# One-hot selectors of a two-layer graph network kernel made per couple of units instead of per group of eight edge tiles

## The chip, the cores and the metric

The kernel runs on one core of a Trainium2 chip. The metric is the device time of one execution in microseconds: the median of three runs, with the lowest and the highest beside it. The profile is one further execution, taken by the hardware profiler. Engines are named PE (TensorE), DVE (VectorE), ACT (ScalarE), POOL (GpSimd) and SP (SyncE, which here only starts DMAs).

## The reference

There are 3125 nodes with 128 features and 53125 edges, sorted by destination node. Cut to what matters:

```python
# layer 0: relational graph layer, 8 bases, 32 relations
coef = w_comp[etype]                                  # edges x 8
msg = sum(x[src] @ weight[b] * coef[:, b:b+1] for b in range(8)) * edge_weight
x1 = layernorm(x + relu(segment_sum(msg, dst) + bias0))
# layer 1: residual MLP with batch norm over all nodes
neigh = segment_sum(x1[src] + edge_attr, dst)
h = ((1 + eps) * x1 + neigh) @ W1 + b1                # nodes x 256
out = layernorm(x1 + relu(batchnorm(h)) @ W2 + b2)
```

## The kernel before

**Tiles, units, couples, groups.** The edges lie in 416 tiles of 128. Two tiles are a unit (208), two units a couple (104), four units a group of eight tiles (52), two groups a pair (26). Destinations are sorted, so a unit's destinations lie in a window of 20 nodes: the first tile of a unit reaches over the first 20 of them (`WIDTHS[0]`), the second over 15 (`WIDTHS[1]`).

**The main loop.** For each tile, POOL gathers the 128 source rows of x with an indirect DMA (line 716) into a ring of 16 units. SP loads the edge attributes, a group at a time, into two buffers (line 561). PE sums each unit over its edges: line 999 multiplies the gathered rows with `weighted` (for each edge the one-hot of its place in the window times its 8 coefficients), and line 1005 the attributes with `hot` (the one-hot alone). Both go to one of three PSUM banks, one for each couple. DVE adds a unit's 9 x 20 columns to `sums` in SBUF (line 1509).

**Counts.** In the same loop PE builds an adjacency of counts for layer 1: `counts_of_unit` (line 1020) multiplies `low_hot` (source number modulo 128, line 1385) with `key_hot` (source number divided by 128, and the place in the window, line 1388). DVE makes these key one-hots in `keys_hot`, two of each for a unit, into a ring of six units. ACT copies the counts from PSUM to the adjacency ring (lines 800 to 804), DVE adds the shared column (line 1479), SP stores each pair to DRAM (line 568), and ACT zeroes the other half of the ring (line 778). Counts run at 9/8 of the pace of the sums (`counted`).

**Layer 1 inside the loop.** As soon as 512 nodes have their sums, PE multiplies them with the bases (line 1029), and their norm and split follow on DVE (lines 1401 to 1437). Planned runs of products of x1 with stored counts follow on PE (line 1053, `RUNS`), added by DVE at line 1463 (`add_block`); a run's two banks are free again when that add is done. What is left of this work comes behind the loop.

**The one-hots of the change.** `places_hot(g, s)` (line 1297) makes `hot` for a group with two instructions, of 4 x 20 and 4 x 15 elements, and `weight_hot(g, s)` (line 1307) makes `weighted` from it with two, of 4 x 8 x 20 and 4 x 8 x 15 elements. Both tensors have two buffers of a group. Groups 0 and 1 are made ahead of the loop (lines 1371 to 1373), and group g + 2 at the end of the odd couple that ends group g (lines 1535 to 1537). PE waits for `select_ready` at the first unit of a group (line 994), and SP for the same semaphore where it loads stored counts over coefficients that were used up (lines 593 and 612).

**What sets the order.** Each engine runs its own list, in order. An iteration w of DVE is: load of register values (line 1482, every second couple; a load for the shared columns with it, once a group; line 1451 where a run is to be added), wait for the sums of couple w, the two adds of line 1509, the key one-hots, the add of a run, the shared columns, pieces of norm and split, and in odd couples the one-hots of group g + 2:

```python
for c in range(min(U, counted(2 * w - 2) + KEYRING), min(U, counted(2 * w) + KEYRING)):
    keys_hot(c)
...
if w % 2 == 1 and g + 2 < GROUPS:
    places_hot(g + 2, g)
    weight_hot(g + 2, g)
```

SP's list has the store of a pair ahead of the attribute loads that follow it, so a late shared column holds them up. PE's list for a unit is: the sums, one or two units of counts, then pieces of layer 1.

Of the kernel before, what the change touches and what calls it, by code (L numbers as in the profile page):

```python
# [9 lines left out]
ALU = mybir.AluOpType  # L10
# [5 lines left out]
P = 128  # L16
# [4 lines left out]
GROUP = 8  # L21
UNIT = 2
RING = 4
PAIR = 2
KEYRING = 6
# [9 lines left out]
def gnn_resnorm_kernel(nc, x, src, dst, edge_attr, etype, norm, weight, w_comp, bias0,  # L35
# [13 lines left out]
    B = weight.shape[0]  # L49
# [5 lines left out]
    U = T // UNIT  # L55
    GU = GROUP // UNIT
    COUPLES = U // 2
# [37 lines left out]
    def counted(u):  # L95
        return max(0, min(U, 9 * (u + 1) // 8))
# [76 lines left out]
    with ExitStack() as ctx:  # L173
# [12 lines left out]
        def weighted_tiles(s, i):  # L186
            lo = s * HALF * B * sum(WIDTHS) + i * HALF * B * WIDTHS[0]
            return weighted_flat[:, lo:lo + HALF * B * WIDTHS[i]].rearrange("p (t b n) -> p t b n", b=B, n=WIDTHS[i])
# [87 lines left out]
        def hot_tiles(s, i):  # L276
            lo = s * HALF * sum(WIDTHS) + i * HALF * WIDTHS[0]
            return hot_flat[:, lo:lo + HALF * WIDTHS[i]].rearrange("p (t n) -> p t n", n=WIDTHS[i])
# [243 lines left out]
        def _(sp):  # L522
# [32 lines left out]
            with sp.If(wide < 1):  # L555
# [33 lines left out]
                def load_run(n):  # L589
                    w, b, first, last, place, step = RUNS[n]  # L590
                    stored(b)
                    if place >= NEARS + FARS:
                        sp.wait_ge(select_ready, (place - NEARS - FARS + 1) * FREE_COEF)
                    else:
                        chunks = 3 if place >= NEARS else last - first
                        sp.wait_ge(x1_back, chunks)
                        sp.wait_ge(parts_ready, chunks)
                    if run_uses(n):
                        sp.wait_ge(nbr_mm, run_uses(n)[-1] + 1)
                    sp.dma_start(run_buffer(n), counts_of(b, first * CT, last * CT)).then_inc(run_in[place], 16)  # L600
# [4 lines left out]
                def load_last(b):  # L605
                    place = LOAD_ORDER.index(b)
                    stored(b)
                    if place < 4:
                        sp.wait_ge(x1_back, LOOPED)
                        sp.wait_ge(parts_ready, LOOPED)  # L610
                    elif place < 6:
                        sp.wait_ge(select_ready, GROUPS)
                        sp.wait_ge(nbr_mm, last_use(range(NEARS + FARS, NEARS + FARS + COEFS)))
                    elif place < 8:
                        sp.wait_ge(nbr_mm, last_use(range(NEARS + FARS)))
                    elif place == 12:
                        sp.wait_ge(counts_mm, U)
                    else:
                        sp.wait_ge(sums_mm, COUPLES)
                    sp.dma_start(last_buffer(b), counts_of(b, LAST_RUNS[b][1], HIGHS)).then_inc(last_in[place], 16)  # L620
# [299 lines left out]
        def _(pe):  # L920
# [64 lines left out]
            def narrow_sums():  # L985
# [3 lines left out]
                def sums_of_unit(u):  # L989
                    g, s, w = u // GU, u // GU % 2, u // 2  # L990
                    pe.wait_ge(gather_in[u % RU], (u // RU + 1) * 16 * UNIT)
                    if u % GU == 0:
                        pe.wait_ge(attrs_in[s], (g // 2 + (2 if g + 1 == GROUPS else 1)) * 16)
                        pe.wait_ge(select_ready, g + 1)
                    if u % 2 == 0 and w >= 3:
                        pe.wait_ge(added, 2 * (w - 2))
                    ps = unit_psum(u)
# [219 lines left out]
        def _(dve):  # L1217
# [73 lines left out]
                    norm_t[:, c * 32:(c + 1) * 32].unsqueeze(2).to_broadcast([P, 32, B]),  # L1291
                    ALU.mult).then_inc(coef_ready, 1)

            def places_hot(g, s):

                for i, n in enumerate(WIDTHS):
                    last = nc.vector.tensor_tensor(
                        hot_tiles(s % 2, i),
                        rel_t[:, g * GROUP + i:(g + 1) * GROUP:UNIT].unsqueeze(2).to_broadcast([P, HALF, n]),
                        iota_win[:, 0:n].unsqueeze(1).to_broadcast([P, HALF, n]), ALU.is_equal)  # L1300
                last.then_inc(hot_ready, 1)

            def weight_hot(g, s):

                dve.wait_ge(hot_ready, g + 1)
                for i, n in enumerate(WIDTHS):
                    last = nc.vector.tensor_tensor(  # L1307
                        weighted_tiles(s % 2, i), hot_tiles(s % 2, i).unsqueeze(2).to_broadcast([P, HALF, B, n]),
                        coef[:, g * GROUP + i:(g + 1) * GROUP:UNIT, :].unsqueeze(3).to_broadcast([P, HALF, B, n]),
                        ALU.mult)  # L1310
                last.then_inc(select_ready, 1)

# [55 lines left out]
                    coefficients((k - 3) // 2)  # L1368
            coefficients(STEPS - 1)
            dve.wait_ge(coef_ready, 1)  # L1370
            for g in range(2):
                places_hot(g, g)
                weight_hot(g, g)
            dve.wait_ge(coef_ready, STEPS)
            dve.wait_ge(zeroed, 2)

# [89 lines left out]
            def narrow_sums():  # L1466
# [20 lines left out]
                for w in range(COUPLES):  # L1487
# [16 lines left out]
                    for j in range(2):  # L1504
# [2 lines left out]
                        if u:  # L1507
                            dve.wait_ge(added, u)
                        nc.vector.tensor_tensor(window, unit_psum(u), window, ALU.add).then_inc(added, 1)  # L1509
                    for c in range(min(U, counted(2 * w - 2) + KEYRING), min(U, counted(2 * w) + KEYRING)):  # L1510
                        keys_hot(c)
                    if w - 1 in RUN_AT:
                        n = RUN_AT[w - 1]
                        dve.wait_ge(added, 2 * w + 2)
# [17 lines left out]
                        mask_last(rel_t, key_t)  # L1532
                    if w == FIRST[0] // 2 + 12:
                        zero_rest_parts()
                    if w % 2 == 1 and g + 2 < GROUPS:
                        places_hot(g + 2, g)
                        weight_hot(g + 2, g)
                dve.wait_ge(added, U)
                if COUPLES - 1 in RUN_AT:
                    add_block(NRUNS - 1, run_bank(NRUNS - 1), block_bases(RUNS[-1][1]))  # L1540
# [173 lines left out]
```

## Time and profile before

| | us |
|---|---|
| median of 3 runs (lowest, highest) | 646.81 (646.38, 647.44) |
| the profiled execution | 649.65 |
| its span, first to last instruction | 647.7 |
| mean granted TensorE clock, share of full | 0.873 |

The span is cut by time, from its start: until 43 us the edge lists are turned and the coefficients made; from 43 to 560 the main loop runs; behind it come the rest of layer 1, the hidden layer and the output. Busy times are shares of a stretch; an engine's idle time is put down to what ended it, and "issue" is idle time that nothing in the profile explains. Idle time of an engine that is not the bound costs nothing.

### The profile page before, as it was taken

How to read it: one execution, taken by the hardware profiler on the slowest of the kernel's cores; microseconds unless marked ns; L12 is line 12 of the kernel's file. 1: busy time of each engine (PE TensorE's matmuls, PEld its weight loads, DVE VectorE, ACT ScalarE, POOL GpSimd, SP SyncE). 2: the span in 40 equal slices, each digit the busy share in tenths (PEclk: the TensorE clock that was granted, in tenths of full speed). 3: DMA queues.
4: the chain of work that ended last, by engine and by line, in shares of the span. 5: the costliest groups of instructions: out<-in, count | busy, mean ns of one | idle time of the engine just before them, and what ended most of it. 6: DMA issues, size and time to landing. Idle time of an engine off the chain costs nothing.

```text
span 647.7 us, 13295 instructions
## 1 busy us (share of the span) xinstructions
PE 532.5 (82%) x3971; PEld 451.8 (70%) x3971; DVE 493.8 (76%) x1866; ACT 294.5 (45%) x672; POOL 414.1 (64%) x434
## 2 busy tenths in 40 slices
PE   4778678897958957869897979869989889999893
PEld 2458567777948756767776866758877769778573
DVE  6998887879978888878788787579878745265357
ACT  9826555555654347255545524552545100000374
POOL 6777777777777777777777777777777775000000
PEclk9978787798768998899978979876989969999997
DMA  5424646665676667366667847584666956930003
GB/s 128 120 52 115 171 142 173 193 178 153 171 212 197 192 181 198 101 209 180 214 190 223 238 136 232 177 261 138 192 222 192 276 140 198 341 137 3 2 2 100
DMA packets 96491, 108.21 MB, mean 167 GB/s; under 512 B 10773, under 2 KB 80390, under 8 KB 96418
## 3 DMA queue, kind: packets, MB, share of 16 engines
q1 hardware_dynamic: 80354, 79.25, 40.4%
q0 software_dynamic: 13312, 27.29, 15.5%
q10 hardware_dynamic: 2752, 0.79, 0.6%
q8 instruction: 34, 0.56, 0.4%
q14 instruction: 39, 0.32, 0.2%
HBM read 81.73 MB, written 25.56 MB: 166 GB/s over the span
## 4 chain that ended last, share of the span: by engine, by line
DVE 37%; PE 37%; issue 9%; DVEq 6%; DMA 6%; ACT 4%; SPq 1%; ACTq 0%
PE psum L1053 10%; DVE etype_hot L1388 8%; PE psum L999 8%; DVE sums_flat L1509 6%; DVE etype_hot L1385 5%; PE psum L1029 5%; PE psum L1005 5%; PE psum L1020 4%; DVE adj_flat L1479 4%; DMA adjacency<-adj_flat 4%; DVE weighted L1307 3%; DVEq L1451 2%; DVE adj_flat L1283 1%; ACT adj_flat L778 1%; PE psum L1183 1%
## 5 line engine op out<-in xcount | busy, mean ns | idle before, releaser
L716 POOL DMA_INDIRECT gathered_flat<-in_x_dram,src_i x416 | 411.9, 990 | 129.7 <-issue 122.2
L999 PE MATMUL psum<-weighted,gathered_flat 128*128 128x160 f32 (+1 forms) x832 | 163.5, 327 | 31.8 <-DMA attrs<-in_edge_attr_dram 13.3
L999 PEld LDWEIGHTS psum<-weighted,gathered_flat 128*128 128x128 f32 x832 | 144.8, 224 | 43.9 <-issue 42.2
L778 ACT ACTIVATE adj_flat<-zero_col 128x450 f16<-128x450 f32 x208 | 108.8, 582 | 109.0 <-DMA adjacency<-adj_flat 98.4
L1388 DVE TENSOR_SCALAR etype_hot<-iota_key,key_t 128x300 f16<-128x300 f16 (+1 forms) x416 | 136.2, 330 | 0.0
L1020 PE MATMUL psum<-etype_hot 128*128 128x300 f16 (+2 forms) x624 | 111.4, 298 | 24.4 <-ACT adj_flat L804 16.1
L1005 PEld LDWEIGHTS psum<-hot,attrs 128*128 128x128 f32 x832 | 129.4, 222 | 0.0
L1509 DVE TENSOR_TENSOR sums_flat<-psum,sums_flat 128x180 f32 x208 | 71.7, 345 | 74.3 <-PE psum L1005 39.9
L1005 PE MATMUL psum<-hot,attrs 128*128 128x20 f32 (+1 forms) x832 | 124.7, 267 | 0.0
L804 ACT ACTIVATE adj_flat<-psum 128x475 f32 x182 | 107.6, 591 | 0.4 <-issue 0.4
L1385 DVE TENSOR_SCALAR etype_hot<-iota_key,gathered_flat 128x128 f16<-128x128 f16 x416 | 105.9, 255 | 0.2
L1020 PEld LDWEIGHTS psum<-etype_hot 128*128 128x128 f16 x624 | 69.1, 133 | 37.5 <-DVE etype_hot L1388 15.0
L802 ACT ACTIVATE gathered_flat<-psum 128x25 f16<-128x25 f32 x182 | 35.0, 192 | 122.0 <-PE psum L1020 100.5
L1053 PE MATMUL psum<-sums_flat 128*128 128x264 f16 x594 | 78.6, 292 | 11.7 <-DVE sums_flat L1463 11.7
L1053 PEld LDWEIGHTS psum<-sums_flat 128*128 128x128 bf16 x594 | 60.7, 104 | 26.1 <-issue 14.1
L1307 DVE TENSOR_TENSOR weighted<-hot,coef 128x640 f32<-128x640 f32 x104 | 72.7, 740 | 1.8
L1479 DVE TENSOR_TENSOR adj_flat<-gathered_flat,adj_flat 128x25 f16 x182 | 47.8, 265 | 21.4 <-DVE adj_flat L1479 16.9
L1463 DVE TENSOR_TENSOR sums_flat<-psum,sums_flat 128x132 f32 x130 | 38.1, 293 | 22.5 <-DVE sums_flat L1463 6.0
L1029 PE MATMUL psum<-sums_flat,gathered_flat 128*128 128x512 f32 (+1 forms) x112 | 46.7, 550 | 2.2 <-DVE sums_flat L1463 2.2
L1053 PE MATMUL psum<-coef,sums_flat 128*128 128x264 f16 x294 | 39.8, 289 | 9.3 <-DVE sums_flat L1463 9.1
L1053 PEld LDWEIGHTS psum<-coef,sums_flat 128*128 128x128 bf16 x294 | 29.7, 103 | 17.6 <-issue 12.2
L1029 PEld LDWEIGHTS psum<-sums_flat,gathered_flat 128*128 128x128 f32 x112 | 18.5, 190 | 16.3 <-issue 16.2
(144 smaller groups left out, 343.7 us busy)
## 6 DMA issues: line engine op xcount, KB each, us to landing
attrs<-in_edge_attr_dram SPq DMA_DIRECT2D x51, 512.0 KB
adjacency<-adj_flat SPq DMA_DIRECT2D x26, 900.0 KB, 4.9
sums_flat<-adjacency SPq DMA_DIRECT2D x13, 576.0 KB, 7.6
gathered_flat<-in_x_dram,src_i POOLq DMA_INDIRECT x416, 3.0
coef<-adjacency SPq DMA_DIRECT2D x20, 288.0 KB, 7.4
sums_flat<-adjacency SPq DMA_DIRECT2D x6, 648.0 KB, 7.7
sums_flat<-adjacency SPq DMA_DIRECT2D x10, 288.0 KB, 8.6
out_dram<-gathered_flat SPq DMA_DIRECT2D x6, 256.0 KB
```

Source lines behind the costliest of these rows:

```text
L716: pool.indirect_dma_start(gathered[:, t % (RING * GROUP), :], None, x[:, :], bass.IndirectOffsetOnAxis(src_i[:, t:t + 1], 0)).then_inc(gat ...
L778: piece = nc.scalar.activation(adj_ring[:, s, j * size:(j + 1) * size], zero_col[:, 0:1].to_broadcast([P, size]), ACT.Copy)
L804: nc.scalar.activation(target[:, :, bass.ds(places[u % GU] + 1, WIN - 1)], counts[:, :, 1:WIN], ACT.Copy).then_inc(counts_copied, 1)
L999: nc.tensor.matmul(ps[:, 0:B, STARTS[i]:STARTS[i] + WIDTHS[i]], gathered[:, (u * UNIT + i) % (RING * GROUP), 0:F], weighted_tiles(s, i)[:, ...
L1005: last = nc.tensor.matmul(ps[:, B, STARTS[i]:STARTS[i] + WIDTHS[i]], attrs[:, s * GROUP + j, :], hot_tiles(s, i)[:, u % GU, :], start=(i = ...
L1020: last = nc.tensor.matmul(adj_counts(u)[:, :, lo:hi], low_hot[:, u % KEYRING, i, :], source[:, :, lo - STARTS[i]:hi - STARTS[i]], start=(i ...
L1029: product = nc.tensor.matmul(bank, w_base[:, b, :], sums[:, b, k * CHUNK:k * CHUNK + n], start=(b == 0), stop=(b == B - 1))
L1053: product = nc.tensor.matmul(psum[:, bank, 0:BLOCK * SPAN], x1_part(k, c)[:, i * F:(i + 1) * F], counts[:, :, 0:SPAN], start=(h == tiles[0 ...
L1307: last = nc.vector.tensor_tensor(weighted_tiles(s % 2, i), hot_tiles(s % 2, i).unsqueeze(2).to_broadcast([P, HALF, B, n]), coef[:, g * GRO ...
L1385: nc.vector.tensor_scalar(low_hot[:, u % KEYRING, i, :], iota_key[:, 0:P], low_t[:, t:t + 1], None, ALU.is_equal)
L1388: last = nc.vector.tensor_scalar(key_hot[:, u % KEYRING, i, 0:n], iota_key[:, 0:n], key_t[:, t:t + 1], None, ALU.is_equal)
L1509: nc.vector.tensor_tensor(window, unit_psum(u), window, ALU.add).then_inc(added, 1)
```

## The change

The one-hots of a couple (four tiles) are made with two instructions, and the weights of a unit (two tiles) with two. In iteration w they are made for couple w + 4, into the place that couple w has just left: the places right behind the two adds, then half of the key one-hots, the weights of the first unit, the other half of the key one-hots, the weights of the second unit. Ahead of the loop four couples are made in turn. `select_ready` counts units instead of groups, and PE waits for it at every unit.

```diff
@@ sync
                     if place >= NEARS + FARS:
-                        sp.wait_ge(select_ready, (place - NEARS - FARS + 1) * FREE_COEF)
+                        sp.wait_ge(select_ready, (place - NEARS - FARS + 1) * FREE_COEF * GU)
...
-                        sp.wait_ge(select_ready, GROUPS)
+                        sp.wait_ge(select_ready, U)
@@ tensor
                     if u % GU == 0:
                         pe.wait_ge(attrs_in[s], (g // 2 + (2 if g + 1 == GROUPS else 1)) * 16)
-                        pe.wait_ge(select_ready, g + 1)
+                    pe.wait_ge(select_ready, u + 1)
@@ vector
-            def places_hot(g, s):
-
+            def places_hot(w):
+
+                g, lo = 2 * w // GU, 2 * w % GU
                 for i, n in enumerate(WIDTHS):
+                    t = 2 * w * UNIT + i
                     last = nc.vector.tensor_tensor(
-                        hot_tiles(s % 2, i),
-                        rel_t[:, g * GROUP + i:(g + 1) * GROUP:UNIT].unsqueeze(2).to_broadcast([P, HALF, n]),
-                        iota_win[:, 0:n].unsqueeze(1).to_broadcast([P, HALF, n]), ALU.is_equal)
+                        hot_tiles(g % 2, i)[:, lo:lo + 2, :],
+                        rel_t[:, t:t + 2 * UNIT - i:UNIT].unsqueeze(2).to_broadcast([P, 2, n]),
+                        iota_win[:, 0:n].unsqueeze(1).to_broadcast([P, 2, n]), ALU.is_equal)
                 last.then_inc(hot_ready, 1)
 
-            def weight_hot(g, s):
-
-                dve.wait_ge(hot_ready, g + 1)
+            def weight_hot(u):
+
+                g, j = u // GU, u % GU
+                dve.wait_ge(hot_ready, u // 2 + 1)
                 for i, n in enumerate(WIDTHS):
+                    t = u * UNIT + i
                     last = nc.vector.tensor_tensor(
-                        weighted_tiles(s % 2, i), hot_tiles(s % 2, i).unsqueeze(2).to_broadcast([P, HALF, B, n]),
-                        coef[:, g * GROUP + i:(g + 1) * GROUP:UNIT, :].unsqueeze(3).to_broadcast([P, HALF, B, n]),
+                        weighted_tiles(g % 2, i)[:, j, :, :], hot_tiles(g % 2, i)[:, j, :].unsqueeze(1).to_broadcast([P, B, n]),
+                        coef[:, t:t + 1, :].rearrange("p t b -> p (t b)").unsqueeze(2).to_broadcast([P, B, n]),
                         ALU.mult)
                 last.then_inc(select_ready, 1)
...
-            for g in range(2):
-                places_hot(g, g)
-                weight_hot(g, g)
+            for w in range(GU):
+                places_hot(w)
+                for u in range(2 * w, 2 * w + 2):
+                    weight_hot(u)
...
-                    for c in range(min(U, counted(2 * w - 2) + KEYRING), min(U, counted(2 * w) + KEYRING)):
-                        keys_hot(c)
+                    if w + GU < COUPLES:
+                        places_hot(w + GU)
+                    fresh = range(min(U, counted(2 * w - 2) + KEYRING), min(U, counted(2 * w) + KEYRING))
+                    for j in range(2):
+                        for c in fresh[:(len(fresh) + 1) // 2] if j == 0 else fresh[(len(fresh) + 1) // 2:]:
+                            keys_hot(c)
+                        if w + GU < COUPLES:
+                            weight_hot(2 * (w + GU) + j)
...
-                    if w % 2 == 1 and g + 2 < GROUPS:
-                        places_hot(g + 2, g)
-                        weight_hot(g + 2, g)
```

## Rows read from the trace of the kernel before

**Rows 1.** The page: busy time of engines, share of the span, instructions.

```profile
PE 532.5 (82%) x3971; PEld 451.8 (70%) x3971; DVE 493.8 (76%) x1866; ACT 294.5 (45%) x672; POOL 414.1 (64%) x434
```

**Rows 2.** Busy time of each engine in stretches of the span, with granted clock.

```profile
43.00:510.00 467.00, 387.87 (x2717) 336.09 (x2717) 383.12 (x1530) 235.27 (x607) 356.99 (x361) 0.85 0.64 185
510.00:560.00 50.00, 45.18 (x362) 40.97 (x360) 26.80 (x80) 0.89 (x2) 26.70 (x28) 0.90 0.67 208
```

**Rows 3.** POOL's line 716: durations, first and last start, waits (us, times).

```profile
L716 POOL DMA_INDIRECT gathered_flat<-in_x_dram,src_i x416: 940/945/1568, 6.3 to 544.0; - x139
...
  PE psum L1005: 4.5, 14
```

**Rows 4.** Waits from 43 to 510 us: total, times, longest.

```profile
DVE sums_flat L1509 <- PE psum L1005: 22.9, 15, 2.9
DVE sums_flat L1509 <- issue: 17.8, 28, 2.6
PE psum L1053 <- DVE sums_flat L1463: 18.2, 10, 4.3
PE psum L1020 <- DVE etype_hot L1388: 8.0, 6, 4.1
PE psum L999 <- DVE sums_flat L1509: 5.9, 2, 4.3
```

**Rows 5.** The chain that ended last, from 43 to 510 us, by line.

```profile
by line: DVE etype_hot L1388 11.5%; issue 9.6%; PE psum L999 8.7%; DVE sums_flat L1509 7.9%; DVE etype_hot L1385 7.3%; PE psum L1020 5.9%; PE psum L1005 5.8%; PE psum L1029 5.3%; DVE adj_flat L1479 5.3%; DMA adjacency<-adj_flat 5.1%; DVE we
```

**Rows 6.** DVE's groups by form: count, busy us, mean ns, idle before.

```profile
L1307 DVE TENSOR_TENSOR weighted<-hot,coef 128x640 f32<-128x640 f32 x52 | 43.1, 828 | 1.8
L1307 DVE TENSOR_TENSOR weighted<-hot,coef 128x480 f32<-128x480 f32 x52 | 33.9, 651 | 0.0
L1297 DVE TENSOR_TENSOR hot<-rel_t,iota_win 128x80 f32<-128x80 f32 x52 | 12.3, 236 | 0.0
L1297 DVE TENSOR_TENSOR hot<-rel_t,iota_win 128x60 f32<-128x60 f32 x52 | 11.2, 215 | 0.0
```

**Rows 7.** DVE in order of time, from 87 to 91 us: start, us.

```profile
87.56 0.37 DVE L1297 TENSOR_TENSOR hot<-rel_t,iota_win 128x80 f32<-128x80 f32 x2
87.95 1.40 DVE L1307 TENSOR_TENSOR weighted<-hot,coef 128x640 f32<-128x640 f32 x2
89.46 0.83 DVE L1509 TENSOR_TENSOR sums_flat<-psum,sums_flat 128x180 f32 x2
90.20 0.24 DVE L1385 TENSOR_SCALAR etype_hot<-iota_key,gathered_flat 128x128 f16<-128x128 f16 x1
90.36 0.29 DVE L1388 TENSOR_SCALAR etype_hot<-iota_key,key_t 128x300 f16<-128x300 f16 x1
90.57 0.30 DVE L1385 TENSOR_SCALAR etype_hot<-iota_key,gathered_flat 128x128 f16<-128x128 f16 x1
```

**Rows 8.** DVE in order of time, from 189 and from 270 us.

```profile
190.06 0.26 DVE L1479 TENSOR_TENSOR adj_flat<-gathered_flat,adj_flat 128x25 f16 x1
190.56 0.27 DVE L1479 TENSOR_TENSOR adj_flat<-gathered_flat,adj_flat 128x25 f16 x1 [0.23 <-ACT adj_flat L804]
191.17 0.82 DVE L1509 TENSOR_TENSOR sums_flat<-psum,sums_flat 128x180 f32 x2 [0.35 <-issue]
...
270.94 0.27 DVE L1479 TENSOR_TENSOR adj_flat<-gathered_flat,adj_flat 128x25 f16 x1
271.06 0.37 DVE L1297 TENSOR_TENSOR hot<-rel_t,iota_win 128x80 f32<-128x80 f32 x2
```

**Rows 9.** DVE's register loads for the unit's places, line 1482.

```profile
L1482 DVEq TENSOR_LOAD <-base_row x104: 336/344/1639, 46.9 to 551.7; - x104
```

**Rows 10.** DVE in order of time, ahead of the loop, from 40 us.

```profile
40.44 0.36 DVE L1297 TENSOR_TENSOR hot<-rel_t,iota_win 128x80 f32<-128x80 f32 x2
43.86 0.15 DVE L1627 TENSOR_SCALAR one_eps<-eps_col 128x1 f32<-128x1 f32 x1
```

**Rows 11.** Granted clock (0.50, then 1.00) behind a stall of PE.

```profile
91.20:97.80 6.60, 6.60 (x32) 5.81 (x33) 4.75 (x22) 6.20 (x17) 5.08 (x6) 0.50 0.22 68
98.00:101.00 3.00, 3.00 (x30) 2.75 (x28) 2.75 (x13) 0.70 (x2) 2.39 (x3) 1.00 0.96 251
```

**Rows 12.** Waits over the whole span, PE for the weights.

```profile
PE psum L999 <- DVE weighted L1307: 2.3, 1, 2.3
```

## The prediction

> **What bounds the kernel now.** The page's busy times come first: PE 82%, DVE 76%, POOL 64% [rows 1]. No engine stands out, so the loop has to be read by itself. From 43 to 510 us PE is busy for 388 of 467 us and DVE for 383, 82% [rows 2]. From 510 to 560 DVE has only 27 of 50: that end is PE's.
>
> POOL looks like a fixed pace: 416 gathers start from 6.3 to 544.0 us, one in 1.30 us, nearly without a break. It waits for PE only 4.5 us [rows 3], so it is never held back by much, but neither does it set the end: the loop ends at 560, some 13 us behind the last gather's landing (544 and a few us), and the ring of 16 units lets PE fall back further. A slower PE or DVE would move the end at once.
>
> Next, DVE's idle time. Of its 84 us only 22.9 are waits of the window add for PE; 17.8 more are ahead of the same add with no releaser shown [rows 4]. The rest is time between its own instructions (semaphores, register loads), which no other work can fill. So DVE has some 23 us of true slack in 467.
>
> Last, the chain of waits, to turn work into time. In the loop it runs over lines 1388, 1509, 1385 and 1479 for 11.5 + 7.9 + 7.3 + 5.3 = 32% of 467 us, 149 us [rows 5]. What do these four lines occupy in all? By start-to-start times: 416 x 0.16 and 416 x 0.22 for the two key lines, some 185 x 0.37 for the window adds [rows 7], and about 180 x 0.2 for line 1479 [rows 8], together 262 us. So DVE's work lies on the chain for 149/262 = 0.57 of its time. A microsecond added to DVE all along the loop should cost 0.57 us, as long as it is small; the other 43% meets the slack.
>
> **The change part by part.**
>
> *More instructions, same elements.* A group takes 2 + 2 instructions now and 4 + 8 afterwards; the elements are the same. The fixed part of one is read from starts. The 640-element one takes 1.40 - 0.651 = 0.749 us until the next starts [rows 6, 7], the 80-element one 0.37 - 0.215 = 0.155. Their difference, 0.594 us for 560 elements, is 1.06 ns an element, which leaves 0.07 us fixed. Then 160 elements take 0.24 us, 120 take 0.20, 40 take 0.11 and 30 take 0.10. A group afterwards: 4 x 0.24 + 4 x 0.20 + 2 x 0.11 + 2 x 0.10 = 2.18. Before: the first instruction to the one behind a hot, from 40.44 to 43.86 for two groups, 1.71 each [rows 10], which has one exposed wait for `hot_ready` in it (about 0.1, as the weights start at 87.95 and not at 87.56 + 0.155 + 0.13 [rows 7]). Afterwards key one-hots lie between places and weights, so that this wait is gone. The difference is 0.47 us a group, for 50 groups 23.5 us of DVE's time. Bounds of the fixed part: 0.12 - 0.03 = 0.09 for a whole 25-element instruction [rows 8], so no less than 0.05; and at most what the durations give without any overlap, 828 - 640 x 1.06 = 0.15 [rows 6]. That makes the term 15 to 55 us. I take 23.5, since the starts are of the same instructions. On the path 0.57 of it: **+13.4**.
>
> The Trainium skill has a rule that speaks louder against the change ("VectorE: DVE Perf Modes", section on the TRN2 errata): a small operand pays a fixed latency for each instruction, an fp32 tensor_tensor takes (N + 151)/0.96 ns, and many small tiles pay it each. By its 157 ns, 8 more instructions in 50 groups would be 63 us and the path 36. The durations agree (828 ns for 640 elements, where it gives 824 [rows 6]), but successive starts overlap by about half of it, so the sum goes by the starts.
>
> *Cover for the register loads.* In even couples DVE loads the places of a group (0.34 us [rows 9]) right behind the long weights, and the next add follows 0.11 us after them (87.95 + 1.40 to 89.46 [rows 7]). Afterwards a 0.27 us instruction stands there, as at 190.56, where the add follows 0.34 us later [rows 8]. That is 0.23 x 50 = 11.5 us of DVE's time, between 0 (where the add waits for PE anyway) and 17 (the whole load). On the path 0.57 of it: **+6.6**.
>
> *Ahead of the loop.* Four couples of 6 instructions take 4.4 us instead of 3.4 [rows 10], and `hot_ready` is waited for uncovered four times, not twice, at 0.1. All of it lies ahead of the first key one-hots, and PE stalls on them already. **+1.3**. That PE can begin unit 0's sums sooner gives nothing, since its counts wait for the keys. Bounds 0 and 2.
>
> *Order within an iteration.* The run adds and shared columns come about 1.1 us later (2.18 a group, two couples). PE waits for run adds 10 times, 18.2 us in all [rows 4]; with 1.1 us on each that is up to 11, and late shared columns hold up SP's stores and, behind these in its queue, the attribute loads. Against that, no block of 1.8 us stands ahead of an even couple's adds and keys any more; PE's waits for these are 8.0 + 5.9 = 13.9 us [rows 4]. I take +4 and -4, a third of each: **0**, with -14 and +11 as bounds.
>
> *Waits.* PE's wait for `select_ready` at each unit is free: DVE makes couple w + 4 in iteration w, and the three PSUM banks keep PE within three couples of DVE. SP's waits on it ask for the same tiles, which are made in the same iteration as before. Each costs nothing unless DVE's one-hots fall behind; then all of DVE is behind.
>
> Sum: 13.4 + 6.6 + 1.3 + 0 = 21.3, rounded to 21 us. The profiled execution took 649.65 us; it would take 670.7. The median of the runs shown is 2.84 lower, 646.81, so the forecast is **668 us**.
>
> **The rivals.**
>
> *Drained pipe, DVE the bound outright (slower still).* If each small instruction costs 0.15 us alone, DVE gets 55 + 11.5 us more, which eats the 23 us of slack and is then paid in full: 1.3 + 66.5 - 23 = +45, 692 us. Against it: the starts in rows 7. Chance 0.07.
>
> *Absorbed.* DVE's slack in front of the window adds (22.9 and part of 17.8 [rows 4]) takes most of the 35 us; what is left is 35 - 30 + 1.3 = +6, 653 us. For it: PE is as busy as DVE, and a chain names one of two nearly equal engines. Against it: 0.57 of DVE's work on the chain. Chance 0.18, and 0.05 for no change within the measurement.
>
> *PE's stalls go (faster).* The other side. PE stood still for up to 4.1 us on key one-hots that were behind a weights block; behind that stall its clock was granted 0.50, half of 2.4 GHz, for the next 6.6 us, and 1.00 after that [rows 11]. Evenly spread keys could save the 13.9 us and, for the two waits over 4 us, 3.3 us each of slow clock: 20 us at most. If half of that comes and DVE's extra work falls into its slack, it is 1.3 - 10 = -9, 638 us. It decides once PE's key stalls, and not DVE's throughput, set the pace. Against it: from 43 to 510 us DVE waits for PE more than PE for keys (22.9 against 8.0 [rows 4]), and spreading does not make DVE's keys earlier on average. Chance 0.12.
>
> *The change does nothing of what it says*, that is, PE never waited for the selectors: this is so already: PE waited for them once, 2.3 us, at the first unit [rows 12]. It only takes away a ground for a gain.
>
> **The numbers.** The forecast, between 658 and 690, has 0.58; the rivals 0.07, 0.18 + 0.05 and 0.12. About 0.2% (1.3 us) is what a measurement here can tell from no change. Slower 0.58 + 0.07 + 0.18 = 0.83, same 0.05, faster 0.12. The range leaves out the faster case and most of the slowest, some 0.2: 646 to 689.
>
> **What would show it.** In the profile afterwards: lines 1297 and 1307 with 208 and 416 instructions, near 195 and 320 ns, DVE's busy time in the loop up by 40 us or more (durations overlap), its share over 85%, its waits for PE under 15 us, the add of line 1509 with more idle time put down to issue, PE with more idle time ahead of lines 1020 and 1053, and the end of the window adds some 20 us later. Tail and POOL unchanged but for POOL's waits on PE, which grow as the ring fills. The forecast is wrong if the starts of 160-element instructions lie 0.3 us apart, if DVE's waits for PE stay at 23 us or grow, or if PE's granted clock in the loop rises well over 0.85.

## The result and the profile after

The changed kernel is slower: 694.70 us median (689.32 to 699.00) against 649.59 for the kernel before in the same comparison, ratio 1.069 (95% interval 1.065 to 1.074), +45 us. The forecast was +21, 668 us, with a range up to 689. Its profiled execution took 693.94 us for a span of 692.1.

The window adds of DVE, 185 by 510 us before, reach that number at about 553 us: the loss is spread evenly over the loop (+43 us there), and what follows takes 139 us instead of 138. The page's busy times, against [rows 1]:

```profile
PE 540.0 (78%) x3971; PEld 456.7 (66%) x3971; DVE 521.6 (75%) x2282; ACT 294.9 (43%) x672; POOL 417.8 (60%) x434
```

Below, the stretches that answer to [rows 2] (busy time and count of PE, weight loads, DVE, ACT, POOL, then granted clock, DMA share, GB/s).

```profile
43.00:553.00 510.00, 392.03 (x2699) 337.50 (x2699) 407.95 (x1905) 235.04 (x607) 371.14 (x370) 0.83 0.59 171
553.00:604.00 51.00, 47.61 (x371) 43.57 (x370) 29.23 (x113) 1.22 (x3) 16.35 (x18) 0.87 0.61 193
```

DVE's busy time grew by 408 - 383 = 25 us, its idle time from 84 to 102, by 18. Together these are the 43 us. DVE's share did not rise (80%), and neither engine comes near to being full.

The new instructions by form, against [rows 6]:

```profile
L1311 DVE TENSOR_TENSOR weighted<-hot,coef 128x160 f32<-128x160 f32 x208 | 65.8, 317 | 0.5
L1311 DVE TENSOR_TENSOR weighted<-hot,coef 128x120 f32<-128x120 f32 x208 | 57.3, 275 | 0.0
L1299 DVE TENSOR_TENSOR hot<-rel_t,iota_win 128x40 f32<-128x40 f32 x104 | 20.1, 193 | 0.0
L1299 DVE TENSOR_TENSOR hot<-rel_t,iota_win 128x30 f32<-128x30 f32 x104 | 19.1, 184 | 0.0
```

DVE in order of time in one couple of the changed kernel:

```profile
192.15 0.29 DVE L1299 TENSOR_TENSOR hot<-rel_t,iota_win 128x40 f32<-128x40 f32 x2
192.36 0.25 DVE L1390 TENSOR_SCALAR etype_hot<-iota_key,gathered_flat 128x128 f16<-128x128 f16 x1
...
193.22 0.50 DVE L1311 TENSOR_TENSOR weighted<-hot,coef 128x160 f32<-128x160 f32 x2
193.65 0.24 DVE L1390 TENSOR_SCALAR etype_hot<-iota_key,gathered_flat 128x128 f16<-128x128 f16 x1
```

Two places take 0.21 us until the next start, two weights 0.43, as forecast (0.11 + 0.10 and 0.24 + 0.20). Durations of 317 ns are not what they cost: the next instruction starts before one has ended.

The waits from 43 to 553 us, against [rows 4] (total, times, longest); the last three are of ACT, PE and POOL:

```profile
DVE sums_flat L1514 <- issue: 35.6, 48, 2.7
DVE sums_flat L1514 <- PE psum L1005: 26.2, 23, 3.2
...
PE psum L1053 <- DVE sums_flat L1468: 33.8, 17, 5.6
PE psum L1020 <- DVE etype_hot L1393: 10.5, 6, 3.8
...
ACT gathered_flat L802 <- DVE adj_flat L1484: 47.1, 20, 4.3
PE psum L1044 <- DVE sums_flat L1423: 15.2, 4, 4.6
POOL gathered_flat L716 <- PE psum L1005: 34.9, 28, 6.0
```

Two rows of the kernel before, from 43 to 510 us:

```profile
ACT gathered_flat L802 <- DVE adj_flat L1479: 19.9, 10, 3.8
...
PE psum L1044 <- DVE sums_flat L1418: 3.3, 2, 2.7
```

DVE's wait for PE did not shrink (22.9 before, 26.2 now), so its slack absorbed nothing in sum. The idle time ahead of the window adds with no releaser shown doubled, from 17.8 to 35.6, which is as much as DVE's idle time grew. And everything that DVE hands on late in an iteration makes others wait longer: the run adds PE (18.2 to 33.8), the norm PE (3.3 to 15.2), the shared columns ACT (19.9 to 47.1). POOL, which hardly ever waited (4.5 us [rows 3]), now waits 34.9 us because PE lets its ring fill up. PE itself was busy for only 4 us more in the loop; the rest of the 43 us is its idle time.

### The profile page after: what moved, and what is told of

Read it like the earlier page. It is cut to its first block, busy times and chain, and to the rows that moved or that the text cites. A ratio compares the mean times of both kernels' runs of the same rounds, so it can differ in the third digit from the quotient of the medians.

```text
span 692.1 us, 13816 instructions
## 1 busy us (share of the span) xinstructions
PE 540.0 (78%) x3971; PEld 456.7 (66%) x3971; DVE 521.6 (75%) x2282; ACT 294.9 (43%) x672; POOL 417.8 (60%) x434
## 4 chain that ended last, share of the span: by engine, by line
DVE 29%; PE 22%; issue 6%; DMA 5%; DVEq 4%; ACT 4%; ACTq 0%
PE psum L1053 10%; DVE etype_hot L1393 5%; DVE weighted L1311 5%; DMA adjacency<-adj_flat 5%; DVE etype_hot L1390 4%; DVE sums_flat L1514 4%; PE psum L999 3%; PE psum L1029 3%; DVE adj_flat L1484 3%; PE psum L1005 2%; ACT adj_flat L778 2%; DVE sums_flat L1468 1%; DVEq L1456 1%; PE psum L1183 1%; ACT adj_flat L804 1%
## 5 line engine op out<-in xcount | busy, mean ns | idle before, releaser
L999 PE MATMUL psum<-weighted,gathered_flat 128*128 128x160 f32 (+1 forms) x832 | 166.7, 331 | 28.8 <-issue 27.5
L999 PEld LDWEIGHTS psum<-weighted,gathered_flat 128*128 128x128 f32 x832 | 148.4, 229 | 41.6 <-issue 38.3
L1393 DVE TENSOR_SCALAR etype_hot<-iota_key,key_t 128x300 f16<-128x300 f16 (+1 forms) x416 | 133.6, 322 | 0.0
L1005 PEld LDWEIGHTS psum<-hot,attrs 128*128 128x128 f32 x832 | 130.9, 224 | 0.0
L1311 DVE TENSOR_TENSOR weighted<-hot,coef 128x160 f32<-128x160 f32 (+1 forms) x416 | 104.9, 296 | 0.5
L802 ACT ACTIVATE gathered_flat<-psum 128x25 f16<-128x25 f32 x182 | 34.9, 192 | 148.7 <-PE psum L1020 100.4
L1053 PE MATMUL psum<-sums_flat 128*128 128x264 f16 x594 | 76.7, 288 | 17.0 <-DVE sums_flat L1468 17.0
L1484 DVE TENSOR_TENSOR adj_flat<-gathered_flat,adj_flat 128x25 f16 x182 | 48.1, 267 | 20.4 <-DVE adj_flat L1484 17.3
L1053 PE MATMUL psum<-coef,sums_flat 128*128 128x264 f16 x294 | 41.9, 299 | 21.2 <-DVE sums_flat L1468 21.2
L1029 PE MATMUL psum<-sums_flat,gathered_flat 128*128 128x512 f32 (+1 forms) x112 | 48.4, 566 | 5.4 <-DVE sums_flat L1468 5.4
L1053 PEld LDWEIGHTS psum<-coef,sums_flat 128*128 128x128 bf16 x294 | 30.4, 106 | 31.0 <-issue 24.5
```

What stands on the lines that cost most here:

```text
L999: nc.tensor.matmul(ps[:, 0:B, STARTS[i]:STARTS[i] + WIDTHS[i]], gathered[:, (u * UNIT + i) % (RING * GROUP), 0:F], weighted_tiles(s, i)[:, ...
L1005: last = nc.tensor.matmul(ps[:, B, STARTS[i]:STARTS[i] + WIDTHS[i]], attrs[:, s * GROUP + j, :], hot_tiles(s, i)[:, u % GU, :], start=(i = ...
L1029: product = nc.tensor.matmul(bank, w_base[:, b, :], sums[:, b, k * CHUNK:k * CHUNK + n], start=(b == 0), stop=(b == B - 1))
L1053: product = nc.tensor.matmul(psum[:, bank, 0:BLOCK * SPAN], x1_part(k, c)[:, i * F:(i + 1) * F], counts[:, :, 0:SPAN], start=(h == tiles[0 ...
L1311: last = nc.vector.tensor_tensor(weighted_tiles(g % 2, i)[:, j, :, :], hot_tiles(g % 2, i)[:, j, :].unsqueeze(1).to_broadcast([P, B, n]), ...
L1393: last = nc.vector.tensor_scalar(key_hot[:, u % KEYRING, i, 0:n], iota_key[:, 0:n], key_t[:, t:t + 1], None, ALU.is_equal)
```

## The experiments

All times are against the kernel before in the same comparison; the differences in us are the ratio less one, times its median (about 650). An interval of half a per cent to either side is 3.3 us, so two rows of the table that lie under 5 us apart are hardly told apart.

| kernel | ratio, 95% interval | us |
|---|---|---|
| changed kernel | 1.069 (1.065 to 1.074) | +45.0 |
| small_block | 1.047 (1.042 to 1.053) | +30.7 |
| big_early | 1.047 (1.041 to 1.052) | +30.2 |
| small_each_end | 1.022 (1.017 to 1.027) | +14.4 |
| after_loads_early | 1.038 (1.033 to 1.043) | +24.6 |
| before_pad | 1.024 (1.019 to 1.029) | +15.4 |
| big_early_loads | 1.036 (1.033 to 1.040) | +23.5 |
| couple_end | 1.017 (1.013 to 1.020) | +10.8 |
| split_big | 1.017 (1.013 to 1.022) | +11.1 |
| big_keys_loads | 1.011 (1.003 to 1.018) | +6.9 |
| big_shared_loads | 0.999 (0.996 to 1.002) | -0.8 |
| pad_early | 1.025 (1.019 to 1.032) | +16.5 |
| loads_behind_adds | 1.019 (1.013 to 1.024) | +12.1 |
| after_keys_first | 1.083 (1.079 to 1.087) | +53.7 |
| after_keys_loads | 1.048 (1.043 to 1.052) | +30.9 |
| big_shared | 1.003 (1.000 to 1.005) | +1.7 |
| small_block_loads | 1.045 (1.037 to 1.054) | +29.4 |

### First: instructions, place, register loads

Two theories are set against each other in the expectations. In theory 1 DVE is the bound outright, and each microsecond of its time costs one. In theory 2 the place of the one-hots is what costs: other work of DVE comes late, and added instructions count only by 0.57. A register load is called covered where other instructions of DVE run beside it, so that it leaves no idle time.

**small_block.** The 12 small instructions of a group, one block at the end of the odd couple:

```diff
+                    if w % 2 == 1 and w + GU < COUPLES:
+                        for v in (w + GU - 1, w + GU):
+                            places_hot(v)
+                            for u in range(2 * v, 2 * v + 2):
+                                weight_hot(u)
```

> The 12 small instructions of a group, in one block where the 4 large ones stood (end of the odd couple). Nothing else moves. Theory 1 (DVE is the bound outright, each microsecond of its time costs one): the 23.5 us of added instructions in full and 1.3 ahead of the loop, +23 to +27 us over before. Theory 2 (the price of the change is its place: run adds, shared columns and norm pieces come late, and the instructions count only by the 0.57 of the prediction): +13 to +16.

**small_each_end.** The same instructions, six at the end of each couple:

```diff
+                    if w + GU < COUPLES:
+                        places_hot(w + GU)
+                        for u in range(2 * (w + GU), 2 * (w + GU) + 2):
+                            weight_hot(u)
```

> The 6 small instructions of a couple at the end of each couple, behind shared columns and norm pieces. Theory 1: 24 us of instructions and start as in small_block, and the register loads ahead of each couple covered, so +18 to +25. Theory 2: +10 to +15, as nothing of a couple comes late any more.

**big_early.** No instruction added: the block of before moved ahead of the keys.

```diff
+                    if w % 2 == 1 and g + 2 < GROUPS:
+                        places_hot(g + 2, g)
+                        weight_hot(g + 2, g)
                     for c in range(min(U, counted(2 * w - 2) + KEYRING), min(U, counted(2 * w) + KEYRING)):
                         keys_hot(c)
```

> The 4 large instructions of a group, unchanged, but right behind the window adds of the odd couple, ahead of its key one-hots. Theory 1: no instruction is added; only the register loads lose their cover, +8 to +18 us. Theory 2: keys, run adds and shared columns of every odd couple come 1.8 us later, +25 us or more. If neither cover nor place counts, 0.

**after_loads_early.** The changed kernel; two of its register loads (places, and the shares' where a group is new) moved from the start of the iteration:

```diff
+                        if j == 1:
+                            if w % 2 == 1 and w + 1 < COUPLES:
+                                places = group_values(g + 1, 0, N - 1)
...
                         if w + GU < COUPLES:
                             weight_hot(2 * (w + GU) + j)
```

> The changed kernel with the register loads for places and shares moved ahead of the second unit's weights, so that a long instruction covers them again; all else as changed. Theory 1: 12 to 18 us of the +45 come back, +27 to +33 over before. Theory 2: little comes back, +40 to +45.

Measured: +30.7, +14.4, +30.2, +24.6. So neither theory holds by itself. With all the small instructions in it small_each_end costs 14 us, which is theory 2's number. But a block of them costs 31, above both theories; and merely moving the old block costs 30 with nothing added, as theory 2 says. The last run is clear: 20 of the 45 us come back when two of the loads stand ahead of the second unit's weights instead of just ahead of the adds. DVE's waits in it, over the whole span, where the changed kernel has 36.3 us of issue ahead of the adds:

```profile
DVE sums_flat L1510 <- PE psum L1005: 47.5, 32, 4.0
DVE adj_flat L1484 <- DVE adj_flat L1484: 17.4, 73, 0.2
DVE sums_flat L1510 <- issue: 11.8, 25, 0.6
```

24.5 us of that idle time went (4.4 of it came back in front of the weights), and the kernel gained 20. small_each_end agrees from the other side: it has 12.1 us there, fewer than the kernel before (18.2 over the whole span).

Two things keep small_each_end from being a clean price of the instructions. Its weights follow their places directly, so each couple also holds the wait for `hot_ready` that the changed kernel hides behind key one-hots. The same sequence stands ahead of the loop and takes 1.19 us a couple (4.78 for four); in the changed kernel places and weights take 0.21 + 2 x 0.43 = 1.07. That is 12 us of DVE's time more in 100 couples. And its idle time ahead of the adds is 6 us less than before the change.

The profiles show one more difference between it and after_loads_early, in PE's own time. The pages' busy times of small_each_end, then of after_loads_early:

```profile
PE 531.2 (80%) x3971; PEld 450.4 (68%) x3971; DVE 524.3 (79%) x2282; ACT 295.1 (45%) x672; POOL 405.8 (61%) x434
...
PE 547.9 (81%) x3971; PEld 463.9 (69%) x3971; DVE 521.0 (77%) x2282; ACT 294.8 (44%) x672; POOL 419.4 (62%) x434
```

The same 3971 matmuls kept PE busy for 17 us longer in after_loads_early, whose granted clock over the span was 0.857 against 0.872 in small_each_end. The two spans differ by 13.6 us.

### Second: the price of a microsecond of DVE

**before_pad.** An idle instruction behind the weights of each group:

```diff
                 last.then_inc(select_ready, 1)
+                dve.wait_ge(padded, g)
+                nc.vector.tensor_reduce(pad_col[:, :], iota_wide[:, :].unsqueeze(1).to_broadcast([P, 4, WIDE]),
+                                        AX_XY, ALU.max).then_inc(padded, 1)
```

> The kernel before with one idle instruction of DVE per group behind the weights (a maximum over 500 fp32 elements, about 0.6 us; nothing reads it): 50 in the loop, 30 us of DVE time, 1.2 ahead of it, no instruction made smaller, nothing moved. It prices a microsecond of DVE. Full price (theory 1): +28 to +33 us over before. The 0.57 of the prediction: +18. Slack takes most: under +8.

**pad_early.** The same instruction in `if w % 2 == 1 and g + 2 < GROUPS:` between the window adds and the keys; none ahead of the loop.

> before_pad's idle instruction (there +15.4 us for 50 x 0.6 us, at the end of odd couples) right behind the window adds of the odd couple. If DVE's time has one price wherever it lies, +13 to +16 again. If time ahead of keys, run adds and shared columns costs more, +22 us or more.

Two rows of before_pad in order of time:

```profile
91.14 0.67 DVE L1315 TENSOR_REDUCE pad_col<-iota_wide 128x1 f32<-128x500 f32 x1
91.72 0.81 DVE L1513 TENSOR_TENSOR sums_flat<-psum,sums_flat 128x180 f32 x2
```

It takes 0.58 us until the next start, so 52 take 30 us and 50 take 29. They cost 15.4 and 16.5: 0.51 and 0.57 a microsecond, at either place, with 0.4 to 0.7 as the intervals' ends. The 0.57 that the prediction drew from the chain of waits agrees, and for time added this way theory 1 is out. Where the other half went is seen in DVE's waits over the whole span, of the kernel before and of before_pad:

```profile
DVE sums_flat L1509 <- PE psum L1005: 39.9, 23, 6.0
DVE sums_flat L1509 <- issue: 18.2, 29, 2.6
...
DVE sums_flat L1513 <- PE psum L1007: 29.5, 19, 5.6
...
DVE sums_flat L1513 <- issue: 13.7, 22, 1.9
```

Of 30 us added, 10.4 fell into DVE's waits for PE and 4.5 into the idle time of the loads. So here the slack does absorb a part, and an idle instruction behind the weights also covers loads.

**couple_end.** As small_each_end, with a couple's weights in two instructions (320 and 240 elements).

```diff
+                    last = nc.vector.tensor_tensor(
+                        weighted_tiles(g % 2, i)[:, lo:lo + 2, :, :],
+                        hot_tiles(g % 2, i)[:, lo:lo + 2, :].unsqueeze(2).to_broadcast([P, 2, B, n]),
```

> As small_each_end (+14), but the weights of a couple in 2 instructions of 320 and 240 elements instead of 4: 8 instructions a group, not 12, so 4 x 0.07 x 50 = 14 us less of DVE time. At full price: -3 to +3 us over before. At 0.57: +4 to +8.

+10.8, above both ranges: 14 us of DVE time less brought only 3.6, a quarter of a microsecond each (the intervals of the two overlap). Even eight instructions a group instead of four, spread evenly, are slower than the kernel before.

### Third: which work must not come late

**big_early_loads.** big_early with the two loads between places and weights.

> big_early (+30) with the register loads moved ahead of the weights, which cover them again in odd couples. If the lost cover made the +30 (the idle time in front of the window adds with no releaser shown grew by 19 us there), +5 to +14 us over before. If the place ahead of keys, run adds and shared columns made it, +22 to +30.

**big_keys_loads.** The same block behind `keys_hot`, ahead of run add and shared columns.

> The 4 large instructions of a group behind the key one-hots of the odd couple and ahead of run add and shared columns, with the register loads covered. Against big_early_loads (+23.5) only the keys go first. If late keys made that loss, +3 to +8 us over before; if late run adds, shared columns and norm pieces made it, +15 to +24.

**big_shared_loads.** Behind the shared columns; the shares' load is ahead of the keys.

> The same block behind keys, run add and shared columns, ahead of the norm pieces only; loads covered. If shared columns (and behind them the stores, ACT's zeroing and the attribute loads) or run adds are the dear ones, within +5 us of before. If the norm pieces are, +10 to +20.

The same four instructions, moved down the list of the odd couple: +23.5, +6.9, -0.8. Behind the keys 17 us are saved, behind run add and shared columns another 8, and behind the norm pieces (the kernel before) nothing more. A block of 1.8 us must not stand ahead of the keys. It is not DVE's own time that pays: DVE's busy time lies between 493.8 and 497.7 us in all of them. Nor is the block the only thing that changes: in big_early_loads 11.8 us of idle time come up between places and weights, where the loads stand, and 9.0 are left ahead of the adds, of 38.7 in big_early.

PE's busy time splits the two steps. It is 547.4 us in big_early_loads and 547.7 in big_keys_loads, so the first step (17 us) is not in it; in big_shared_loads it is 534.0:

```profile
PE 547.7 (83%) x3971; PEld 464.5 (70%) x3971; DVE 494.9 (75%) x1866; ACT 294.9 (45%) x672; POOL 416.1 (63%) x434
...
PE 534.0 (82%) x3971; PEld 453.3 (70%) x3971; DVE 495.9 (76%) x1866; ACT 294.7 (45%) x672; POOL 416.6 (64%) x434
```

The executions of big_keys_loads went from 651.72 us at a granted clock of 0.885 to 661.32 at 0.857. So the second step, 8 us, is no larger than what goes with the clock in this one kernel, and it is not shown that late run adds or shared columns cost it.

**split_big.** The narrow tile's weights move from the end of the odd couple to the end of the next.

```diff
                         places_hot(g + 2, g)
-                        weight_hot(g + 2, g)
+                        weight_hot(g + 2, g, (0,))
+                    if w % 2 == 0 and w and g + 1 < GROUPS:
+                        weight_hot(g + 1, g + 1, (1,))
```

> Instructions of the kernel before, 4 a group; the narrow tile's weights (480 elements) move from the end of the odd couple to the end of the next even one. No DVE time is added; the longest block shrinks from 1.8 to 1.2 us and the loads ahead of odd couples are covered too, where before only even ones were. If cover and block size are what made small_each_end 12 us cheaper than full price: -5 to -12 us against before. If neither, 0.

+11.1 instead of a gain, with waits of PE that the kernel before hardly has (2.3 us for the weights [rows 12], 5.9 for the window adds [rows 4]):

```profile
PE psum L999 <- DVE sums_flat L1512: 41.4, 15, 6.4
...
PE psum L999 <- DVE weighted L1309: 15.1, 6, 6.3
```

The narrow tile's weights are ready a couple later and PE waits for them. Why its wait for the window adds grew most is not shown. The run says nothing on block size.

**loads_behind_adds.** Loads of shares and run bases from ahead of the window adds to behind them.

> The kernel before with two of its register loads (shares, run bases) moved from ahead of the window adds to behind them. Idle time with no releaser shown in front of the adds was 18 us. If it is these loads, 10 or more of the 18 go, and at 0.5 a microsecond the kernel gains 4 to 9 us against before; if the loads are hidden anyway, 0.

+12.1, not a gain. DVE's waits in it, over the whole span:

```profile
DVE etype_hot L1385 <- issue: 20.0, 28, 2.2
...
DVE etype_hot L1385 <- PE psum L1020: 9.5, 11, 2.4
```

The 18.2 us ahead of the adds fell to 1.0, but 20.0 stand ahead of the keys in their place. So this idle time is the register loads: it moved where they moved. Between adds and keys it costs more than ahead of the adds. That ahead of the adds it was partly a wait for PE anyway would explain this, but was not tested.

### Fourth: the split in the changed kernel itself

**after_keys_first.** The changed kernel, keys of the couple first, then places and both weights. **after_keys_loads** adds the two loads between places and weights.

```diff
                     for c in range(min(U, counted(2 * w - 2) + KEYRING), min(U, counted(2 * w) + KEYRING)):
                         keys_hot(c)
+                    if w + GU < COUPLES:
+                        places_hot(w + GU)
...
+                    if w + GU < COUPLES:
+                        for u in range(2 * (w + GU), 2 * (w + GU) + 2):
+                            weight_hot(u)
```

> The changed kernel with all key one-hots of a couple ahead of its places and weights, which stay ahead of run adds and shared columns; loads uncovered as changed. If late keys are the largest part of the place's price (17 of 24 us for the large block), 10 to 20 of the +45 go, +25 to +35 over before. If small instructions between the keys delay them too little to matter, +40 to +46.

> The same with the register loads covered by the weights. after_loads_early had +24.6 with keys and weights mixed. If keys first and cover both count, +14 to +20 over before, next to small_each_end (+14.4); if the mix of keys and weights is free, +22 to +26.

A miss: +53.7 and +30.9. Putting the keys first, worth 17 us with the large block, costs 9 and 6 us with the small instructions. But the edit does more than that: the weights now follow their places directly and wait for `hot_ready`, as these rows of after_keys_first show.

```profile
192.00 0.29 DVE L1299 TENSOR_TENSOR hot<-rel_t,iota_win 128x40 f32<-128x40 f32 x2
192.33 0.95 DVE L1311 TENSOR_TENSOR weighted<-hot,coef 128x160 f32<-128x160 f32 x4
193.19 0.25 DVE L1484 TENSOR_TENSOR adj_flat<-gathered_flat,adj_flat 128x25 f16 x1
```

A couple takes 1.19 us here and 1.07 in the changed kernel, 12 us of DVE's time in all, which at 0.57 would be 7 us (an estimate), about what the runs lost. So late keys are no large part of the changed kernel's loss, and the run does not show that mixing keys and weights is better by itself. The cover is seen a second time: 23 us between the two, for 29.5 us less idle time ahead of the adds:

```profile
DVE sums_flat L1514 <- issue: 40.5, 53, 2.7
...
DVE sums_flat L1510 <- issue: 11.0, 22, 0.5
```

**big_shared.** big_shared_loads without moving the loads.

> big_shared_loads (-0.8) with the register loads left at the start of the iteration, where no long instruction covers them: the price of the cover alone, at one place, with the instructions of before. By big_early against big_early_loads +6; by the changed kernel against after_loads_early up to +20; 0 if the cover is worth nothing by itself.

+1.7. The run turned out to be a weak test: norm pieces stand between the block and the loads only in a few iterations, so the block covers the loads nearly as before (18.5 us of issue ahead of the adds, 18.2 in the kernel before).

**small_block_loads.** The loads of the places go into the block, and the shares' load ahead of the shared columns (not in the cut below).

```diff
                             for u in range(2 * v, 2 * v + 2):
+                                if u == 2 * (w + GU) + 1:
+                                    places = group_values(g + 1, 0, N - 1)
                                 weight_hot(u)
```

> small_block (+30.7) with the places' load inside the block, ahead of its last weights, and the shares' load ahead of the shared columns instead of at the start of the iteration. small_each_end has the same 12 instructions a group at the end of every couple and costs +14.4; its idle time with no releaser shown ahead of the adds is 16 us less (12.1 against 28.5). If that idle time makes the difference between them, +16 to +22 over before; if the length of the block (2.2 us against 1.1) makes it, +28 to +33.

+29.4: the cover does not tell block from spread. Issue ahead of the adds fell from 28.5 to 9.6 us, 9.2 came up in front of the weights, and 1.3 us were gained, less than the intervals can tell from nothing:

```profile
DVE sums_flat L1510 <- issue: 9.6, 24, 0.5
DVE weighted L1311 <- issue: 9.2, 13, 1.6
```

The same instructions cost 31 in one block a group and 14 in two. Length alone is not the cause either: the block takes 2.4 us (as twice 1.19 ahead of the loop), and before_pad has one of 2.3 us at the same place, idle instruction included, for 15.4.

## Why the prediction was wrong

The sign was right, the size was not: +21 against +45. Two terms of the sum failed: the cover for the register loads, which was far too small, and the order within an iteration, which was put at nothing. Term by term:

- **More instructions, same elements: the working was right, its price only in part tested.** 0.43 us for two weights, 0.21 for two places, as worked out; DVE busy +25 us against 23.5. The price of 0.57 from the chain was 0.51 to 0.57 when it was measured with idle instructions. With the 1.3 ahead of the loop (the couples there take 40.20 to 44.98, 4.78 us against 3.42) the two terms make 14.7. That small_each_end measured +14.4 is partly luck: it has some 12 us of DVE's time more, and 6 us less idle time ahead of the adds. In couple_end the same price would give about 7, and 10.8 were measured.
- **Cover for the register loads: the larger failure.** The mechanism was right and the term too small. It was put at 0.23 us x 50 groups x 0.57 = 6.6, with 17 us of DVE's time as its upper bound. The idle time is the loads' (it moves with them), but it grew by 18 us, not 11.5. The prediction counted the load of the places alone; that the loads of shares and run bases lost their cover too is likely: the longest idle stretch ahead of the adds is 2.7 us, and the loads of line 1482, for places and shares both, take 1.6 at most [rows 9]. How much each kind of load has of the 18 us was not measured. And idle time cost its full length in the changed kernel, not 0.57 of it: what was removed, less the 4.4 and 4.1 us that came up in front of the weights, is 20.1 us for 20.4 gained (after_loads_early), and 25.4 for 22.8 (after_keys_loads). At that price the 18 us are 18 us of time, about three times the term. Why the price was so high is not shown; in small_block_loads 9.7 us removed paid 1.3.
- **Order within an iteration: the second failure.** "+4 and -4: 0", with +11 as the upper bound. The changed kernel with covered loads is still 10 us above the same instructions at the end of each couple (24.6 against 14.4), although these have the extra 12 us of DVE's time. The gain of evenly spread keys did not come: PE's wait for keys rose from 8.0 to 10.5 us. In the changed kernel the run adds, norm and shared columns are waited for longer. But between after_loads_early and small_each_end only PE's wait for run adds is longer (24.7 against 19.0 us); its wait for the norm (8.7 against 12.5) and ACT's for the shared columns (25.7 against 30.9) are shorter, and PE was busy for 17 us longer at a lower clock. So that the order costs 10 us or more is shown; whether late items or PE's clock carry it stays open.
- From the kernel before to the changed one the runs lead by 14.4 (small_each_end), 10.2 (after_loads_early) and 20.4 us, the 45. The split is by differences of runs in one order of removal, and as said none of the three steps is one term of the sum alone.

The rivals: *drained pipe* gave 692 us, close to what was measured, but not for its reason: it is luck. Two places start 0.21 us before the next instruction and two weights 0.43, as forecast, and DVE's waits for PE were not eaten. The rule of the Trainium skill ("VectorE: DVE Perf Modes", the section on the TRN2 errata), (N + 151)/0.96 ns, gives 324 ns for 160 elements, and the row has 317. As a duration it agrees; as a price its fixed part, 157 ns an instruction, would be double the 70 ns that the starts show. *Absorbed* falls: DVE's wait for PE stayed. *PE's stalls go* falls with it. Of the signs named beforehand, four were right (instruction counts and near durations, issue ahead of the adds, PE's idle time ahead of 1020 and 1053, POOL's waits); four were wrong: DVE's busy time up 40, its share over 85%, its waits for PE under 15, the end of the window adds some 20 us later (43). One of the signs against the forecast came: DVE's waits for PE did not fall below 23 us, but stood at 26.2.

**What stays open.** Why a microsecond costs so differently: 0.5 for an idle instruction, about 1 for uncovered loads in the changed kernel, 0.4 for them from big_early to big_early_loads (17.9 us of idle time less, 6.7 gained), 0.1 in small_block, 0.25 from small_each_end to couple_end; and why one block of small instructions costs twice what two do. The runs show these prices; no run shows their cause. A rival that no run held fixed is PE's granted clock. In the loop it was 0.85 before and 0.83 in the changed kernel, and PE's busy time for the same matmuls went from 527.8 us (couple_end) to 547.9 (after_loads_early). Late work makes PE wait, and behind one such wait its clock was granted 0.50 for 6.6 us [rows 11], so a part of each price may be PE's slower matmuls. One may argue that PE, ACT and SP each wait for a different item of DVE's list, so that the price depends on which item is next needed; that was not tested. No version beat the kernel before.

## What to carry to other kernels

Splitting work into smaller instructions has a fixed price for each, read from the distance of starts, and the share of an engine's lines on the chain gave a fair price for idle time added evenly (0.57 against 0.51 and 0.57). But a change of order is not priced by that: list what each item of an in-order engine is waited for by, and put work that nobody needs soon behind all of it. And look at what a long instruction covers before you break it up: register loads left 18 us of idle time more here once the long instructions were gone, and taking it away gave back 20 of the 45 us, though with the small instructions in one block the same move gave almost nothing.

## What was not expected of the hardware

Loads of register values by DVE take 0.34 us at the median, but up to 1.6 us (line 1482 [rows 9]); those of line 1451 take 0.52 us at the median and up to 2.7. Idle time ahead of the window adds reached 2.7 us too. Loads run beside vector instructions: standing ahead of the second unit's weights they left 11.8 + 4.4 us open, instead of 36.3; moved behind an add of 0.35 us, 20.0 us of them lay open. POOL's gathers kept their 0.945 us at the median in both kernels:

```profile
L1451 DVEq TENSOR_LOAD <-base_row x65: 507/522/2666, 184.2 to 605.3; - x65
```
